# A looped gate network and fourteen experts on eight cores: fewer semaphores in the loop, sums begun at its end, weights and tail in other places

## The chip, the cores and the metric

One Trainium2 chip, one program on all 8 of its cores. The time is the device time of the slowest core, in microseconds (us). Engines by their short names: PE (TensorE, matmuls; PEld its weight loads), DVE (VectorE), ACT (ScalarE), POOL (GpSimd), SP (the queue that issues nearly all DMAs).

## The reference, cut to what matters

```python
# layer 0, "cond": a gated recurrence over 1024 steps (batch 2, width 256)
z = sigmoid(x_t @ W_z + h @ U_z + vz);  r = sigmoid(x_t @ W_r + h @ U_r + vr)
hh = tanh(x_t @ W + r * h @ U + vh);    h = (1 - z) * h + z * hh
# layer 0, ffn: softmax gate, top 2 of 14 experts
out = clip(h + sum_top2 w_e * (gelu(h @ w1[e] + b1[e]) @ w2[e] + b2[e]), -100, 100)
x = x + out
# layer 1: y = per-channel normalised mix of x (weight * cond, dnorm = rsqrt(sum w*w + 1e-8))
# then a feed-forward in quantised numbers: weights ternary, activations rounded to 8 bits
# of their row's largest magnitude:  down( silu(gate(q(y))) * up(q(y)) ),  added to x
```

## The kernel before, in words

The recurrence is solved by iteration over whole sequences. Each core takes every fourth token of one batch entry in the end, but computes the states of all 1024 steps, in four blocks of 256 columns (`NBL = 4`). A block's work is numbered by `n`; `b = n % 4` is the block.

- **Start**, `n` 0 to 3: PE multiplies x by the three input weights (Z_, U_, R_). ACT makes sigmoids and tanh, DVE's `enter` puts the sums into `pre`, and a scan (`scan16`) gives first states. `bias(i, gt)` adds the condition's share to a gate's bias (`vb_made`); `low_w` makes the low halves of split weights. The order of both among the other DVE instructions is written by hand.
- **Rough rounds**, `n` 4 to 15: three rounds in 16 bits (`rough_r`, `rough_u`, `rough_z`), scanned into `state16`.
- **A pass** of a hardware loop (`Fori`), `n` 16 to 27: one exact round (`exact_*`, 20 matmuls of 256 columns for each gate and block) and two rounds of differences (`delta_*`, 6 matmuls). DVE does `take`, `edge`, `scan`, `change` and `low_part`; ACT does `gate`, `high_part`, `kept`. At its end `verdict` decides from two sums on PE (`p_flag`) whether another pass is needed; with these inputs one pass is run. `next_limit` loads the number of further passes on each of the three engines. The states go to `hT_hi`, `hT_lo`, `hT_all`, for two token tiles of 128.
- **Experts**: `logits`, a softmax and top 2 on DVE in small instructions, then for each expert `up` (24 matmuls, two halves), `hidden` on ACT (Gelu), `hidden_low` on DVE, `down` (24 matmuls), `accumulate` on DVE. ACT's `high` and DVE's `low` split each expert's weights into two 16-bit parts, `low(e, 1)` one expert ahead and `low(e, 0)` three. `magnitudes` (three reduces of 128x2048), `weight_scales` and nine `ternary` instructions prepare the last layer's weights between the experts on DVE.
- **Last layer**: the mix, a chain of small instructions for the scale of each row (`x_chain`), rounding, transposes, gate and up products, Silu, `products`, `steps` (largest magnitude, its inverse), `integers`, transposes, the last product, and the store.

All order between engines and within DVE is by hand-written semaphores. One DVE instruction that reads what the one before wrote waits on a semaphore which that one increments. At the end of a pass every semaphore is counted down by its own instruction.

Of the kernel before, what the change touches and what calls it, by code (L numbers as in the profile page):

```python
# [57 lines left out]
def build(nc, a):  # L58
    ctx = ExitStack()
    with ctx:  # L60
        def sb(name, shape, dt=F32):
# [104 lines left out]
        msum, dnorm, x_max, x_step, x_inv, x_scale, g_step, u_step, h_max, h_step, h_inv, d_step = (  # L166
            cut(room, 8344 + NT * i, NT) for i in range(12))
# [20 lines left out]
        def p_dn(e, t):  # L188
# [10 lines left out]
            "r_pre", "u_pre", "z_pre", "r_in", "zu_in", "rg_s", "cand_s", "zg_s", "zt_s", "keep_s",  # L199
            "q_s", "h_s", "first_h", "d_rh_s", "d_h_s", "rh32_s", "taken_s", "edge_s", "scanned", "zs_s",  # L200
            "hi_s", "masked", "u_masked", "early_states", "late_states", "hT_made", "hT_low", "lo_r", "lo_z", "lo_u", "early_hi", "early_lo",
            "moved_s", "worst_s", "worst_summed", "far_s", "far_made", "far_summed", "limit_pe", "limit_act", "limit_dve",
            "loop_done",
            "hT_hi_made", "hi_made", "lo_made", "gelu_made", "hid32_made", "logits_made", "gchain", "ex_asked", "ex_made",
# [3 lines left out]
            "hh_made", "h_chain", "hr_made", "hq_made", "hqT_made", "hqT_copied", "hqT_last", "down_mm", "out_made")}  # L208
# [4 lines left out]
        ld_e = [ctx.enter_context(nc.semaphore(f"ld_e{e}")) for e in range(NE)]  # L213

# [47 lines left out]
        def _(pool):  # L262
# [27 lines left out]
            g.tensor_tensor(dnorm[:], msum[:], mhalf[:], ALU.pow).then_inc(s["dnorm_made"], 1)  # L290

        @block.tensor
        def _(pe):
# [46 lines left out]
            def exact_r(n):  # L340
                bank_free(R_, n)
                project(R_, n)
                pe.wait_ge(s["first_h"], n - FIRST + 1)
                products(R_, n, u_hi, before(n))
                pe.wait_ge(s["u_lo_made"], 1)
                products(R_, n, u_lo, before(n)).then_inc(s["r_pre"], 1)

            def exact_z(n):
# [4 lines left out]
                products(Z_, n, u_lo, before(n)).then_inc(s["z_pre"], 1)  # L353

            def exact_u(n):
# [5 lines left out]
                products(U_, n, u_lo, rh_kept[:, n % NBL]).then_inc(s["u_pre"], 1)  # L361

            def delta_r(n):
# [3 lines left out]
                products(R_, n, u_hi, d_h[:, n // NBL % 2, n % NBL]).then_inc(s["r_pre"], 1)  # L367

            def delta_z(n):
                bank_free(Z_, n)  # L370
                inject(Z_, n, ident_in, (0, 1))
                products(Z_, n, u_hi, d_h[:, n // NBL % 2, n % NBL]).then_inc(s["z_pre"], 1)

            def delta_u(n):
# [3 lines left out]
                products(U_, n, u_hi, d_rh[:, n % 2]).then_inc(s["u_pre"], 1)  # L378
# [43 lines left out]
            pe.sem_inc(s["hT_low"], NT)  # L422
            bodies = pe.alloc_register("bodies_pe")
            pe.reg_mov(bodies, MAX_BODIES)
            with pe.Fori(0, bodies):
                pe.wait_ge(s["hT_low"], NT)
                pe.sem_inc(s["hT_low"], -NT)
                for n in range(FIRST, DELTA):
# [15 lines left out]
                mm(p_flag[:, 0:1], ones[:], moved_5[:, NBL:NBL + 1], start=True, stop=True, skip_group_check=True).then_inc(s["worst_summed"], 1)  # L444
                delta_u(END - 1)

                pe.wait_ge(s["hT_low"], 1)
                logits(0)
                pe.wait_ge(s["far_made"], 1)
                mm(p_flag[0:1, 2:5], far[:, 2:3], ones[:, 0:3], start=True, stop=True, skip_group_check=True).then_inc(s["far_summed"], 1)  # L450
# [14 lines left out]
            def up(e, half):  # L465
                if half == 0 and e > 1:
                    pe.wait_ge(s["lo_made"], done_at[e, 0])
                if e > 1:
                    pe.wait_ge(s["hid32_made"], 2 * (e - 2) + half + 1)
# [839 lines left out]
```

## Time and profile before

| | us |
|---|---|
| median of 3 runs | 245.91 (245.48 to 246.25) |
| the profiled execution | 246.99 |
| its span, slowest core (6) | 245.5 |
| spans of the other cores | 241.5 to 243.8 |

The span is from the first to the last instruction of a core; 1.49 us of the profiled execution lie outside it. A row of the timeline gives start, length, engine, line and operation, the count of merged instructions, and in brackets the engine's idle time just before, with what ended it. Lines are those of the kernel before.

### The profile page before, as it was taken

The numbers are of one execution on the slowest core, as the hardware profiler recorded it, in microseconds if no ns is written. First come the engines' busy times: TensorE is split into PE (matmuls) and PEld (weight loads), VectorE is DVE, ScalarE is ACT, GpSimd is POOL, SyncE is SP. The second block draws the span as 40 slices with busy tenths as digits, with TensorE's granted clock in tenths as the row PEclk, the third lists the DMA queues.
The fourth block names the chain that finished last, engine by engine and source line by source line (L and its number), as shares of the span: only waits on it lengthen the run. The fifth ranks groups of instructions, "written<-read, shape, count | busy, mean of one in ns | idle before, by whom it ended". The sixth has DMA issues, their size and how long they took to land.

```text
span 245.5 us, 4556 instructions; the slowest of 8 cores (241.5 to 245.5 us)
## 1 busy us (share of the span) xinstructions
PE 185.5 (76%) x1385; PEld 140.1 (57%) x1386; DVE 198.3 (81%) x362; ACT 164.1 (67%) x309; POOL 7.5 (3%) x21
## 2 busy tenths in 40 slices
PE   0256799998999877746349798999887978674744
PEld 0243466667888634423147687888776876442222
DVE  0477779999989999999945768688999999976392
ACT  2247878887888887755659887789876776601730
POOL 5000000000000000000003020000000000000000
PEclk9999999999999999999858999999999999979775
DMA  4999940000291000000006995545000000000001
GB/s 122 302 302 350 344 155 0 4 0 0 92 352 75 1 0 0 3 0 0 1 0 200 266 371 196 171 171 175 3 0 0 3 1 4 0 0 0 0 0 45
DMA packets 4515, 22.77 MB, mean 93 GB/s; under 512 B 894, under 2 KB 1292, under 8 KB 2316
## 3 DMA queue, kind: packets, MB, share of 16 engines
q1 hardware_dynamic: 4348, 22.47, 27.2%
q8 instruction: 12, 0.20, 0.4%
q14 instruction: 11, 0.09, 0.1%
q10 hardware_dynamic: 144, 0.01, 0.0%
HBM read 22.21 MB, written 0.26 MB: 92 GB/s over the span
## 4 chain that ended last, share of the span: by engine, by line
PE 41%; DVE 22%; issue 16%; ACT 14%; DMA 4%; DVEq 1%; ACTq 0%; SPq 0%; PEld 0%; PEldq 0%
PE bank L303 18%; PE bank L486 9%; PE bank L473 7%; DVE w_split_sb L1088 4%; DMA head<-in_first 4%; ACT room L725 3%; PE bank L298 3%; ACT w_split_sb L715 2%; ACT room L630 2%; DVE room L1084 2%; DVE room L938 2%; DVE room L1013 1%; DVE room L944 1%; PE bank L546 1%; DVE room L1158 1%
## 5 line engine op out<-in xcount | busy, mean ns | idle before, releaser
L486 PE MATMUL bank<-w_split_sb,room 128*128 128x256 f16 x336 | 40.5, 279 | 10.3 <-DVE w_split_sb L1088 8.3
L486 PEld LDWEIGHTS bank<-w_split_sb,room 128*128 128x128 f16 x336 | 33.0, 100 | 16.8 <-issue 12.3
L630 ACT ACTIVATE room<-bank,vb_act 128x256 f32<-128x256 f32 x72 | 30.2, 475 | 14.7 <-PE bank L303 14.5
L303 PE MATMUL bank<-parts 128*128 128x256 f16 x192 | 28.9, 308 | 14.2 <-ACT parts L580 8.5
L473 PE MATMUL bank<-hT_hi,w_split_sb 128*128 128x256 f16 x224 | 34.8, 280 | 0.3 <-ACT room L728 0.3
L725 ACT ACTIVATE room<-bank,b_sb 128x256 f32<-128x256 f32 x56 | 23.3, 466 | 15.7 <-DVE room L1084 7.9
L303 PEld LDWEIGHTS bank<-parts 128*128 128x128 f16 x192 | 20.4, 109 | 19.3 <-issue 15.4
L303 PE MATMUL bank<-room,parts 128*128 128x256 f16 x144 | 21.5, 272 | 8.0 <-DVE room L1018 8.0
L298 PE MATMUL bank<-pre,ident_in 128*128 128x512 f16 x72 | 23.8, 385 | 4.4 <-DVE room L944 4.4
L473 PEld LDWEIGHTS bank<-hT_hi,w_split_sb 128*128 128x128 f16 x224 | 22.4, 101 | 3.5 <-issue 0.5
L303 PEld LDWEIGHTS bank<-room,parts 128*128 128x128 f16 x144 | 13.4, 97 | 17.9 <-issue 11.7
L1084 DVE TENSOR_TENSOR room<-room 128x1024 f16<-128x1024 f32 x14 | 17.1, 1222 | 7.9 <-ACT room L728 7.8
L303 PE MATMUL bank<-state,parts 128*128 128x256 f16 x160 | 23.3, 277 | 0.0
L473 PE MATMUL bank<-hT_lo,w_split_sb 128*128 128x256 f16 x112 | 21.9, 278 | 0.0
L857 DVE TENSOR_TENSOR_SCAN state<-keep,taken 128x515 f16<-128x515 f16 x16 | 19.6, 1228 | 0.2
L1088 DVE SCALAR_TENSOR_TENSOR w_split_sb<-main,w_split_sb 128x1024 f16<-128x1024 f32 x16 | 19.2, 1220 | 0.4 <-ACT w_split_sb L715 0.2
L728 ACT ACTIVATE room<-room 128x512 f16<-128x512 f32 x28 | 17.7, 632 | 2.6
L303 PEld LDWEIGHTS bank<-state,parts 128*128 128x128 f16 x160 | 15.9, 99 | 5.0 <-issue 0.6
L715 ACT ACTIVATE w_split_sb<-main 128x1024 f16<-128x1024 f32 x16 | 16.3, 1042 | 0.0
L938 DVE TENSOR_TENSOR_SCAN room<-room 128x515 f32<-128x515 f32 x12 | 14.7, 1228 | 0.8
L1158 DVE SCALAR_TENSOR_TENSOR room<-bank,room 128x256 f32<-128x256 f32 x28 | 12.3, 479 | 1.8 <-PE bank L486 1.6
L473 PEld LDWEIGHTS bank<-hT_lo,w_split_sb 128*128 128x128 f16 x112 | 11.2, 100 | 1.5
(185 smaller groups left out, 281.9 us busy)
## 6 DMA issues: line engine op xcount, KB each, us to landing
main<-in_w SPq DMA_DIRECT2D x10, 1024.0 KB, 12.9
head<-in_w SPq DMA_DIRECT2D x4, 1024.0 KB, 9.0
head<-in_first SPq DMA_DIRECT2D x2, 768.0 KB, 9.9
head<-in_first SPq DMA_DIRECT2D x2, 512.0 KB, 8.9
pre<-in_wgT SPq DMA_DIRECT2D x1, 1024.0 KB, 13.1
pre<-in_wuT SPq DMA_DIRECT2D x1, 1024.0 KB, 14.5
pre<-in_wdT SPq DMA_DIRECT2D x1, 1024.0 KB, 16.3
head<-in_uw SPq DMA_DIRECT2D x1, 768.0 KB, 13.0
```

What stands on the lines that cost most here:

```text
L298: mm(sums(gt, n)[:], weights[:], pre[:, part, gt, n % NBL], start=(part == pieces[0]), stop=True, skip_group_check=True)
L303: last = mm(sum_m(gt, n, m), weights[:, gt, k, m * P:(m + 1) * P], values[:, k], start=(first and k + m == 0), stop=True, skip_group_check ...
L473: last = mm(p_up[e % 2][half][:, f % 2 * TOK:(f % 2 + 1) * TOK], w1_part(e, part)[:, k, f * P:(f + 1) * P], states[:, k], start=(i + k == ...
L486: last = mm(p_dn(e, t), values[:, e % 2, f, t * P:(t + 1) * P], w2_part(e, part)[:, f], start=(i + f == 0), stop=(i == 2 and f == KF - 1), ...
L630: last = A(values[:, n % of, m], sum_m(gt, n, m), ACT.Tanh, bias=vb_act[:, gt * KD + m:gt * KD + m + 1], scale=0.5 / SUM_SCALE)
L715: A(w_part(e, which, 0), w_raw(e, which), ACT.Copy, scale=W_SCALE).then_inc(s["hi_made"], 1)
L725: A(hid[:, f], p_up[e % 2][half][:, f % 2 * TOK:(f % 2 + 1) * TOK], ACT.Gelu, bias=b1_sb[:, e, f:f + 1], scale=1.0 / PRE_SCALE).then_inc(s ...
L728: A(hid_hi[:, e % 2, 2 * half:2 * half + 2], hid[:, 2 * half:2 * half + 2], ACT.Copy).then_inc(s["hid32_made"], 1)
L857: V.tensor_tensor_scan(flat(state16[:, n % NBL])[:, 0:SPAN], flat(keep16[:, n % 3])[:, 0:SPAN], flat(taken16[:, n % 2])[:, 0:SPAN], 0.0, A ...
L938: V.tensor_tensor_scan(flat(state32[:, n % NBL])[:, 0:SPAN], flat(keep[:, n % 3])[:, 0:SPAN], flat(taken[:, n % 2])[:, 0:SPAN], 0.0, ALU.m ...
L1084: V.tensor_tensor(hid_lo[:, e % 2], hid, hid_hi[:, e % 2], ALU.subtract).then_inc(s["hid_made"], 1)
L1088: V.scalar_tensor_tensor(out=w_part(e, which, 1), in0=w_raw(e, which), scalar=W_SCALE, in1=w_part(e, which, 0), op0=ALU.mult, op1=ALU.subt ...
```

## The change

1. **Start.** `low_w(1)` and `low_w(2)` go behind the scans of blocks 0 and 1; `bias(2, R_)` goes ahead of `enter(U_, 0)`. PE waits for it only before the R_ product of block 1, not before all three.
2. **Last rough round.** It is scanned into `state32`. `state16` is then made by four ACT copies (`first_states`), two at the head of each pass behind the load of ACT's table and two behind the first gates. Four such copies at the end of a pass go. ACT's warm-up at the head asks for Exp instead of Tanh, and the load for Exp behind the loop goes.
3. **Semaphores of the pass.** `r_pre`, `z_pre`, `u_pre` become one (`sums_made`), ACT's results for DVE one (`gates_made`), and DVE's on itself one (`own`). Some waits that others imply go, and most of the instructions that count down.
4. **End of a pass.** The second `p_flag` matmul goes ahead of the logits. Behind `logits(0)` PE does the first token tile's share of `up` for experts 0 and 1 (48 matmuls of 128 columns, inside the loop). The second tile's share, 48 more, follows `logits(1)`, which waits for `hT_made` alone. Before, 48 matmuls of 256 columns did both.
5. **Last layer's weights.** `magnitudes` at experts 3, 4, 5 (before 5, 6, 7); scales at 6 (8); `ternary` at 6 to 10 (8 to 12).
6. **Tail.** Two of the small instructions ahead of the first rounding go (POOL makes a floor beforehand). Silu's table is asked for ahead of it. Product, magnitude and rounding of the hidden values go by halves of 512 columns, shared between ACT and DVE.

```diff
@@ start
-                if n == 1:
-                    pe.wait_ge(s["vb_made"], 3)
+                    if (n, gt) == (1, R_):
+                        pe.wait_ge(s["vb_made"], 3)
-            low_w(1, U_)
             dve.wait_ge(s["edges_made"], 9)
+                if n == 0:
+                    bias(2, R_)
                 enter(U_, n).then_inc(s["zu_in"], 1)
                 scan16(n, "h_s")
-                    bias(2, R_)
-                    low_w(2, R_)
                     masked_sum()
+                    low_w(1, U_)
+                if n == 1:
+                    low_w(2, R_)
@@ states of the last rough round
+                states = state16 if n < LAST_ROUGH else state32
-                A(warm[:, 2:3], warm[:, 0:1], ACT.Tanh)
+                A(warm[:, 2:3], warm[:, 0:1], ACT.Exp)
+                first_states(0)
+                first_states(1)
                 for n in range(FIRST, DELTA):
                     exact_r(n)
+                    if n - FIRST < 2:
+                        first_states(n - FIRST + 2)
-                for b in range(NBL):
-                    A(state16[:, b, :, 0:BL + 1], state32[:, b, :, 0:BL + 1], ACT.Copy, scale=S_SCALE / 2).then_inc(s["first_h"], 1)
-            A(warm[:, 3:4], warm[:, 0:1], ACT.Exp)
@@ semaphores of the pass
             def take(n):
-                dve.wait_ge(s["keep_s"], n - FIRST + 1)
-                dve.wait_ge(s["cand_s"], n + 1)
+                dve.wait_ge(s["gates_made"], with_u(n))
             def scan(n):
-                if n % NBL == 0:
-                    dve.wait_ge(s["masked"], 2 + (n - FIRST) // NBL)
-                dve.wait_ge(s["taken_s"], n + 1)
-                dve.wait_ge(s["edge_s"], n + 1)
+                settled()
             def change(n):
-                dve.wait_ge(s["scanned"], (n - NBL - FIRST + 1))
@@ end of a pass
                 delta_u(END - 1)
+                pe.wait_ge(s["far_made"], 1)
+                mm(p_flag[0:1, 2:5], far[:, 2:3], ones[:, 0:3], ...).then_inc(s["flag_summed"], 1)
                 pe.wait_ge(s["hT_low"], 1)
                 logits(0)
-                pe.wait_ge(s["far_made"], 1)
-                mm(p_flag[0:1, 2:5], far[:, 2:3], ones[:, 0:3], ...).then_inc(s["far_summed"], 1)
+                for e in range(2):
+                    up_of_half(e, 0, 0)
+                    up_of_half(e, 1, 0)
@@ behind the loop
-            pe.wait_ge(s["hT_low"], NT)
+            pe.wait_ge(s["hT_made"], NT)
             logits(1).then_inc(s["logits_made"], 1)
-            up(0, 0)
-            up(0, 1)
-            up(1, 0)
-            up(1, 1)
+            pe.wait_ge(s["hT_low"], NT)
+            for e in range(2):
+                for half in range(2):
+                    up_of_half(e, half, 1).then_inc(s["up_made"], 1)
@@ last layer's weights
-                if e in (5, 6, 7):
+                if e in (3, 4, 5):
-                if e == 8:
+                if e == 6:
                     weight_scales()
-                if 8 <= e <= 12:
+                if 6 <= e <= 10:
@@ tail, DVE
-            products(0)
-            steps(0)
-            products(1)
-            integers(0)
-            steps(1)
+            product(0, 0)
+            largest(0, 0)
+            product(0, 1)
+            largest(0, 1)
+            steps(0)
+            product(1, 0)
+            largest(1, 0)
+            for half in range(2):
+                dve.wait_ge(s["hr_made"], half + 1)
+                integers(0, half)
+            product(1, 1)
+            largest(1, 1)
+            steps(1)
```

`up_of_half(e, half, t)` is `up(e, half)` for the 128 tokens of tile `t` alone; `largest(t, half)` is the reduce of 512 columns that `steps` did over 1024.

## Rows read from the trace of the kernel before

**Rows 1.** The page's summary: busy us, share of span, instructions.
```profile
PE 185.5 (76%) x1385; PEld 140.1 (57%) x1386; DVE 198.3 (81%) x362; ACT 164.1 (67%) x309; POOL 7.5 (3%) x21
```
**Rows 2.** Timeline of the start: start us, length, engine, line [idle before].
```profile
19.24 0.13 DVE L797 TENSOR_TENSOR vb<-bank,small 128x2 f32<-128x2 f32 x1
19.87 2.72 PE L303 MATMUL bank<-parts 128*128 128x256 f16 x12 [3.32 <-DVE vb_in L802]
...
27.63 2.72 PE L303 MATMUL bank<-parts 128*128 128x256 f16 x12 [1.36 <-ACT parts L596]
```
**Rows 3.** Timeline at the head of the pass.
```profile
57.72 1.28 ACT L678 ACT_TABLE_LOAD   x1
...
58.37 1.04 PE L303 MATMUL bank<-state,parts 128*128 128x256 f16 x8
...
126.19 2.18 ACT L701 ACTIVATE state<-room 128x514 f16<-128x514 f32 x4
```
**Rows 4.** Timeline of DVE in a difference round.
```profile
100.44 0.17 DVE L845 COPY room<-room 128x2 f32<-128x2 f32 x1
100.71 1.23 DVE L938 TENSOR_TENSOR_SCAN room<-room 128x515 f32<-128x515 f32 x1
```
**Rows 5.** One line's instructions: the sequencers' own at the pass's end.
```profile
L454 PEldq EVENT_SEMAPHORE  x3: 51/51/51, 123.3 to 123.6; - x3
```
```profile
L1058 DVEq EVENT_SEMAPHORE  x5: 21/21/21, 126.8 to 127.1; - x5
```
```profile
L217 PEldq TENSOR_LOAD <-limit x1: 488/488/488, 124.4 to 124.4; - x1
```
**Rows 6.** Timeline from the end of the pass to the first expert.
```profile
122.86 1.00 PE L416 MATMUL bank<-gwT,hT_all 128*128 128x14 f32 x4 [1.93 <-DVE hT_lo L1039]
...
124.30 1.23 DVE L938 TENSOR_TENSOR_SCAN room<-room 128x515 f32<-128x515 f32 x1
...
126.95 1.01 PE L416 MATMUL bank<-gwT,hT_all 128*128 128x14 f32 x4 [2.97 <-DVE hT_lo L1053]
...
129.01 0.19 DVE L1092 TENSOR_SCALAR room<-bank 128x28 f32<-128x28 f32 x1 [2.20 <-DVEq L218]
...
136.00 2.78 PE L486 MATMUL bank<-w_split_sb,room 128*128 128x256 f16 x24 [1.24 <-DVE room L1084]
```
**Rows 7.** Timeline: eight matmuls of 128 columns, at full and at half clock.
```profile
236.20 0.61 PE L554 MATMUL bank<-ident_bf,main 128*128 128x128 bf16 x8 [3.90 <-DVE main L1230]
...
239.51 1.01 PE L554 MATMUL bank<-ident_bf,main 128*128 128x128 bf16 x8 [0.23 <-DVE main L1230]
```
**Rows 8.** Timeline of the experts: DVE, and the last of PE.
```profile
163.32 1.22 DVE L1084 TENSOR_TENSOR room<-room 128x1024 f16<-128x1024 f32 x1 [0.96 <-ACT room L728]
...
171.97 0.87 DVE L1158 SCALAR_TENSOR_TENSOR room<-bank,room 128x256 f32<-128x256 f32 x2
...
178.35 0.87 DVE L1158 SCALAR_TENSOR_TENSOR room<-bank,room 128x256 f32<-128x256 f32 x2
...
204.91 0.87 DVE L1158 SCALAR_TENSOR_TENSOR room<-bank,room 128x256 f32<-128x256 f32 x2
```
```profile
216.47 4.38 PE L486 MATMUL bank<-w_split_sb,room 128*128 128x256 f16 x24 [2.81 <-DVE w_split_sb L1088]
```
**Rows 9.** Windows: width, busy by engine, granted clock, DMA share, GB/s.
```profile
100.00:120.00 20.00, 11.16 (x70) 6.40 (x70) 18.95 (x34) 13.05 (x29) 0.00 (x0) 1.00 0.00 1
```
**Rows 10.** The same windows for cores 6 and 7 (granted clock ahead of DMA share).
```profile
214.00:220.00 6.00, 3.53 (x18) 2.52 (x19) 4.56 (x7) 0.00 (x0) 0.00 (x0) 0.72 0.00 0
```
```profile
214.00:220.00 6.00, 4.86 (x32) 3.63 (x32) 4.57 (x11) 0.00 (x0) 0.00 (x0) 1.00 0.00 0
```
**Rows 11.** Timeline of the tail.
```profile
228.50 1.28 ACT L762 ACT_TABLE_LOAD   x1 [0.96 <-PE bank L546]
...
234.01 1.24 ACT L765 ACTIVATE main<-main,round_up,room 128x1024 f32<-128x1024 f32 x1 [1.36 <-DVE room L1226]
...
242.91 0.48 DVE L1247 SCALAR_TENSOR_TENSOR main<-bank,room 128x256 f32<-128x256 f32 x1 [1.46 <-PE bank L563]
```

More of the change, by code:

```diff
@@ L422, in _, with up_of_half @@
             pe.sem_inc(s["hT_low"], NT)
+            pe.sem_inc(s["hT_made"], NT)
+            def up_of_half(e, half, t):
+                for f in (2 * half, 2 * half + 1):
+                    at = f % 2 * TOK + t * P
+                    for i, (part, states) in enumerate(((0, hT_hi), (1, hT_hi), (0, hT_lo))):
+                        for k in range(KD):
+                            last = mm(p_up[e][half][:, at:at + P], w1_part(e, part)[:, k, f * P:(f + 1) * P],
+                                      states[:, k, t * P:(t + 1) * P], start=(i + k == 0), stop=(i == 2 and k == KD - 1), skip_group_check=True)
+                return last
             bodies = pe.alloc_register("bodies_pe")
@@ L666, in kept @@
                 act.wait_ge(s["zt_s"], n - FIRST + 1)
-                A(keep[:, n % 3, :, 1:BL + 1], zg[:, n % 3], ACT.Copy, scale=-0.5, bias=0.5).then_inc(s["keep_s"], 1)
+                A(keep[:, n % 3, :, 1:BL + 1], zg[:, n % 3], ACT.Copy, scale=-0.5, bias=0.5).then_inc(s["gates_made"], 1)
             def early_split(i):
@@ L672, in early_split, with first_states @@
                 A(w_part(e, which, 0), w_raw(e, which), ACT.Copy, scale=W_SCALE).then_inc(s["early_hi"], 1)
+            def first_states(b):
+                act.wait_ge(s["rough_states"], b + 1)
+                A(state16[:, b, :, 0:BL + 1], state32[:, b, :, 0:BL + 1], ACT.Copy, scale=S_SCALE / 2).then_inc(s["first_h"], 1)
             bodies = act.alloc_register("bodies_act")
@@ L750, in _ @@
                     high(e + 2, 0)
-            act.wait_ge(s["x_chain"], NT + 4)
+            A(warm[:, 3:4], warm[:, 0:1], ACT.Silu)
+            act.wait_ge(s["x_chain"], NT + 2)
             act.wait_ge(s["pool_chain"], 5)
@@ L762, in _, with turned @@
                     A(sg[:, t, half * 512:(half + 1) * 512], p_ffn_gate[t][half][:], ACT.Silu, scale=g_step[:, t:t + 1]).then_inc(s["sg_made"], 1)
-            act.wait_ge(s["h_chain"], 3)
-            A(hr[:, 0], sg[:, 0], ACT.Identity, bias=round_up[:], scale=h_inv[:, 0:1]).then_inc(s["hr_made"], 1)
-            for n in range(2 * NT - 1):
+            def turned(n):
                 t, half = n // 2, n % 2
@@ L770, in _ @@
                   ACT.Copy).then_inc(s["hqT_copied"], 1)
+            for t, half in ((0, 0), (0, 1), (1, 1)):
+                c = slice(half * 512, (half + 1) * 512)
+                act.wait_ge(s["h_chain"], 5 * t + 5)
+                A(hr[:, t, c], sg[:, t, c], ACT.Identity, bias=round_up[:], scale=h_inv[:, t:t + 1]).then_inc(s["hr_made"], 1)
+                if (t, half) == (0, 1):
+                    for n in range(2):
+                        turned(n)
+            turned(2)
         @block.vector
@@ new lines, in take, with edge32 @@
+                    counted(V.tensor_tensor(taken[:, n % 2, :, 1:RES], taken[:, n % 2, :, 1:RES],
+                                            real[:].unsqueeze(1).broadcast_to([P, KD, EDGE]), ALU.mult))
+            def edge32(n):
+                b = n % NBL
+                if b:
+                    counted(V.tensor_copy(taken[:, n % 2, :, 0:1], state32[:, b - 1, :, BL:BL + 1]))
+                else:
+                    counted(V.memset(taken[:, n % 2, :, 0:1], 0.0))
+            def scan(n):
+                settled()
+                scan_ = V.tensor_tensor_scan(flat(state32[:, n % NBL])[:, 0:SPAN], flat(keep[:, n % 3])[:, 0:SPAN],
+                                             flat(taken[:, n % 2])[:, 0:SPAN], 0.0, ALU.mult, ALU.add)
+                if n == LAST + 1:
+                    scan_.then_inc(s["early_states"], 1)
+                elif n == END - 1:
+                    scan_.then_inc(s["late_states"], 1)
+                else:
+                    counted(scan_)
@@ L1242, in _ @@
+            integers(1, 1)
             dve.wait_ge(s["hqT_made"], 2 * NT)
```

238 lines of the change are left out of this document (126 added, 112 removed).

## The prediction

> **What bounds the kernel now.** I read the page's summary first: no engine is busy all the time, DVE is at 81% and PE at 76% [rows 1], so the bound changes from stage to stage and each part of the change has to be priced in its own stage. The chain of waits, read in order of time, names them: the start hangs on one small DVE result; the rough rounds and the exact round are PE without a gap; the difference rounds are DVE, busy 18.95 of 20 us [rows 9]; the turn from the pass to the experts is a relay between ACT, DVE and PE; the experts are PE's up to expert 4 and DVE's from expert 5 on; the tail is a relay again. The timeline of each stage gives the terms below.
>
> **Start: -2.6.** PE stood 3.32 us for the R_ bias [rows 2], which DVE made behind a scan, two `enter`s and a `low_w`. In the new order DVE reaches that bias at about 16.85 (one `low_w`, one `enter` and the scan less ahead of it) instead of 19.24 [rows 2]. ACT's copy into `pre` then starts at 17.5 instead of 19.87, and since PE no longer waits for it with Z_ and U_, ACT finds block 1's sums ready. Followed through ACT's fixed list of instructions with their measured lengths, PE's last block of the start at 25.0 (27.63 before) [rows 2]. The two `low_w` (0.6 us of DVE each) fall into idle time: DVE waited some 3 us for ACT in this stretch. Without that cover they cost 1.2. The inputs are not late: no ACT instruction here waited for one after 13 us.
>
> **Head of the pass: +1.5.** PE needs the first block's `state16` at 58.37 [rows 3]. Before, a DVE scan wrote it long ahead. Now it comes from an ACT copy that stands behind the table load (57.72, 1.28 us) and the warm-up (0.2). It starts near 59.2, takes 0.62 (four took 2.18, so 0.52 each in a row) [rows 3], and PE goes on at 59.9. PE is dense from there to the end of the exact round, so nothing absorbs the 1.5 us. Queued behind the waiting PE instruction are all the round's sums, and ACT's gates, then DVE's last `low_part` wait for those. The three other copies fall into ACT's idle time: it has some 0.5 us to spare in each block. Bounds: 0 if DVE's small slack took it up (it has 0.46 us in the last exact block, so at least 1.0 remains), 2.1 if the second copy went first too.
>
> **Semaphores in the pass: 0.** The gaps between DVE instructions in a difference round are those where an instruction needs what the one before it wrote: 0.10 us from the edge copy's end to the scan's start [rows 4]. That wait stays. The waits that go were satisfied long before and passed while the engine was still at work: all of DVE's idle time in 20 us is 1.05 [rows 9], and the waits that stay explain it. At the end of the pass DVE has eleven count-downs fewer, at 0.075 each [rows 5]. That opens DVE some 1 us earlier behind the loop, but it then waits for the logits, next. Bounds: 0, and the case in which each removed wait costs its own time (a rival below).
>
> **End of the pass: -0.15, and then +1.3.** The flag's matmul no longer stands behind `logits(0)`, so the last scan starts 0.65 earlier than 124.30, and `hT_all` is ready 0.65 earlier too. But `logits(1)` is now queued behind 48 matmuls of 128 columns. Eight such took 0.61 at full and 1.01 at half clock, the last one's drain of 0.24 in each, which makes 0.055 and 0.11 apiece [rows 7]. PE starts them at 123.95, at half clock; before, the clock was back 3 to 4 us after dense work began, so I take 23 at half and 25 at full clock: 2.5 + 1.4, until 127.8. Then PE's sequencer has eight count-downs of 0.13 and the load of 0.49 to do [rows 5], about 2 us with the branch. It works ahead of the array (it counted down at 123.3 while matmuls of 122.86 and later still ran [rows 5, 6]), so 0.2 to 0.3 of it shows. `logits(1)` runs from 128.1 to 128.7, and DVE's first step of the softmax is at 128.85 against 129.01 [rows 6]: the gain of the scan and of the shorter exit is eaten by the new queue. ACT's table for Gelu still loads behind the exponentials, so `hidden(0)` moves by the same 0.15. Bounds: -0.4 (all at full clock) and +3.25 (a rival).
>
> The second tile's 48 matmuls then end near 131.4, while `down(0)` waits until 135.85 for DVE's `hidden_low(0)`, which moves only with ACT. PE idles 4.5 us, where it had idled 1.24 [rows 6]. In the trace of before, `down(13)` came after 2.81 idle, met a low clock (0.72 in mean over the 6 us around it, so half for a part of them) and took 4.38, where a `down` at full clock takes 2.78 [rows 6, 8, 10]. I expect `down(0)` to do the same, +1.6. Some 0.3 of it is slack, since PE waited again before the next sums. Behind `down(0)` are `up(2)`, `down(1)`, the gates' transposes and ACT's copy of them, and all of that chain is late.
>
> On these 128-column matmuls the Trainium skill ("TensorE: Matmul & The Clock Gate", section "Back-to-back issue gap") says that a stream of load and matmul pairs sustains about 81 ns at 128 columns, since the weight load counts too. The trace here shows 55 for the transposes [rows 7]. By the page's figure the 25 at full clock would cost 0.65 more, as an estimate, and the sum would be 244.4. The same skill's page "ScalarE: Activation LUTs", section "Table sets: the hidden batching unit", lists tanh in the set whose anchor is exp; no trace here shows it, and the one load at the head of the pass rests on it.
>
> **Last layer's weights: 0, and the clock -1.6 on a core that had it low.** DVE's period per expert with a reduce of magnitudes is 6.38 [rows 8], against PE's 5.24 (two sets of 24 at 2.62). Moving the reduces two experts up fills two idle times of 0.96 [rows 8], -1.9. DVE is then the bound from expert 3: seven periods (3 of 6.38, one of 7.27 with the scales, 3 of 6.52) from 161.5 bring `accumulate(10)` to 207.5 instead of 204.91 [rows 8]. Before, five periods took 32.94 from 171.97. The last three experts, now without ternaries, are a chain: `down(11)` 2.62, the first half of `up(13)` and its ACT work, `hidden_low` and `low`, together 9.8 from 206.5. `down(13)` thus starts at 216.3, against 216.47 [rows 8]. What was gained early comes back as latency. But PE's idle time ahead of it falls from 2.81 to about 1.9, and I take the clock to hold there: 2.78 instead of 4.38. In the profiled execution four cores had a mean of 0.72 in that stretch, like core 6, and four had 1.00, like core 7 [rows 10].
>
> **Tail: -1.45.** Two small DVE instructions less, 0.27 apart: -0.5. Silu's load (1.28) leaves the path [rows 11]: the first Silu moves from 229.80 to 228.0. The up product that DVE also needs comes only at 228.8, so DVE starts 1.8 earlier at 228.85 and loses part of it to the extra reduces and waits of the halves (product, reduce, clamp: 0.1 between each). The inverse is at 232.6, ACT's rounding at 232.7 instead of 234.01 [rows 11]. For the second tile DVE's own list (product, reduce, rounding of one half, integers by halves) ends near 238.1 and 238.4 for the two halves, where the whole ended at 239.4. With transposes, copy and product behind it, the last DVE instruction is at 241.45, not 242.91 [rows 11]. Bounds: -0.5 (if halves give back all of the table's load) and -2.1.
>
> **The sum.** -2.6 + 1.5 + 0 - 0.15 + 1.3 + 0 - 1.6 - 1.45 = -3.0 on the profiled execution: 246.99 - 3.0 = 244.0. That execution is 1.1 above the median of the runs, and its slowest core had the low clock at `down(13)`, as half of the cores had. For the median I count half of that term: 245.91 - 2.2 = **243.7**.
>
> **Rivals.**
> - *The clock holds at `down(0)`.* For it: cores differ in when it falls [rows 10]. Against it: before `down(13)` a shorter idle time was enough. -1.3: **242.4**, chance 0.12.
> - *Narrow matmuls are paced by the weight load.* Between 55 ns and the 109 of a 256-column one, those 25 cost up to 1.35 more ahead of the logits. **245.0** at the upper end, chance 0.10.
>   The Trainium skill's 81 ns (same page and section as above) would be halfway.
> - *The start's gain does not arrive.* PE has the next block's sums early, but the rough rounds are paced by DVE, 19.9 us busy in 20, and if its two `low_w` push its list back, the 2.6 are lost there. For it: DVE's near full load. Against it: its idle time before 30 us. **246.3**, chance 0.12.
> - *Slower: PE becomes the bound at the end of the pass.* If the clock stays low through all 48 (5.3 us), the exit's 2.0 us lie open, and `logits(1)` takes 1.0, the softmax starts 3.25 late instead of 0.15 early. Everything behind waits for it. It decides from about 1.5 us of extra delay. **247.1**, chance 0.12.
> - *Removed waits were real time.* 32 of DVE's waits in the pass go; at 0.075 each [rows 5] in series that is 2.4. Against it: DVE's idle total [rows 9]. **241.3**, chance 0.09.
>
> **How the numbers follow.** Forecast 243.7, chance 0.45, its own range 242.8 to 244.7. A measurement of this kernel can tell about 0.3% (0.74 us) from no change. Faster: 0.45 + 0.12 + 0.10 + 0.09 = 0.76; the lost start is the same, 0.12; the pass's end is slower, 0.12. The range takes in all but that last: 241.3 to 246.4.
>
> **What would show it.** PE's last block of the start near 25.0; a PE gap of 1.5 us at the head of the pass, ended by an ACT copy; unchanged 0.10 before each scan; the softmax's first DVE instruction no earlier relative to the last scan than before; a clock of 0.50 in `down(0)` after more than 4 us idle; DVE without idle time from expert 3 to 10; `down(13)` in 2.8; no table load among the Silus. I am wrong if the order of the first blocks still waits on DVE, if a second table load shows at the head of the pass, or if the logits are over 1.5 us later.

## The result, and the profile after

The changed kernel is slower. Its median is 249.49 us (248.99 to 249.63, 4 runs), beside 245.97 us (245.48 to 246.25, 4 runs) of the kernel before: a ratio of 1.0142, 95% interval 1.012 to 1.0163, where 243.7 was forecast. The profiled execution took 249.63, its slowest core (6) a span of 248.1. The table follows both profiled executions from stage to stage, by the medians over the eight cores:

| us, median of the cores | before | after | moved by |
|---|---|---|---|
| PE's last block of the start | 26.14 | 23.62 | -2.5 |
| first exact sums | 56.61 | 55.62 | -1.0 |
| last scan of the pass | 122.53 | 120.72 | -1.8 |
| first Gelu | 129.77 | 131.09 | +1.3 |
| `down(0)` starts | 134.25 | 135.56 | +1.3 |
| `down(0)` takes | 2.78 | 4.66 | |
| `down(13)` starts | 214.69 | 218.10 | +3.4 |
| the last DVE instruction starts | 240.48 | 242.03 | +1.6 |

Up to the last scan the change brings 1.8 us. Then it loses 3.1 between that scan and the first Gelu and 2.1 more in the experts, and what follows, `down(13)` and the tail, gives 1.8 back. The cores differ by 6 us, much of it because their inputs land at different times (the second one between 8.0 and 12.2 us in these profiles). On core 6 of the changed kernel it landed late, which hides the gain of the start there; that is why the table goes by medians.

The page's summary of the changed kernel, to be held against [rows 1], has busy times within 1.5 us of those before. So the loss is not in added work; it is in waiting and in clock.

```profile
PE 185.6 (75%) x1434; PEld 141.5 (57%) x1434; DVE 197.6 (80%) x367; ACT 164.9 (66%) x311; POOL 7.9 (3%) x23
```

The timeline of core 6, in the order of the stages, first PE at the start [rows 2] and then ACT and PE at the head of the pass [rows 3]:

```profile
18.26 2.72 PE L322 MATMUL bank<-parts 128*128 128x256 f16 x12
22.86 2.72 PE L322 MATMUL bank<-parts 128*128 128x256 f16 x12 [1.87 <-ACT parts L632]
26.97 2.72 PE L322 MATMUL bank<-parts 128*128 128x256 f16 x12 [1.39 <-ACT parts L632]
```
```profile
57.05 1.28 ACT L719 ACT_TABLE_LOAD   x1
58.34 0.20 ACT L719 ACTIVATE warm<-warm 128x1 f32<-128x1 f32 x1
58.45 1.14 ACT L713 ACTIVATE state<-room 128x514 f16<-128x514 f32 x2
```
```profile
56.84 1.47 PE L322 MATMUL bank<-parts 128*128 128x256 f16 x12 [0.51 <-PEq L461]
59.21 1.03 PE L322 MATMUL bank<-state,parts 128*128 128x256 f16 x8 [0.90 <-ACT state L713]
```

The 3.32 us in which PE stood for the bias are gone. At the head of the pass PE now waits 0.90 us for `first_states(0)`, which stands behind the table load, as forecast. The gap between the edge copy's end and the scan, 0.10 before [rows 4], stayed (0.11):

```profile
101.28 0.16 DVE L1008 COPY room<-room 128x2 f32<-128x2 f32 x1
101.55 1.23 DVE L1015 TENSOR_TENSOR_SCAN room<-room 128x515 f32<-128x515 f32 x1
```

The end of the pass, to be held against [rows 6]: PE, DVE, then ACT. Of the 48 early matmuls (L451) only the first and the last rows stand here.

```profile
123.68 1.00 PE L436 MATMUL bank<-gwT,hT_all 128*128 128x14 f32 x4
124.53 0.59 PE L451 MATMUL bank<-hT_hi,w_split_sb 128*128 128x128 f16 x4
...
128.96 0.63 PE L451 MATMUL bank<-hT_hi,w_split_sb 128*128 128x128 f16 x4
129.39 0.42 PE L451 MATMUL bank<-hT_lo,w_split_sb 128*128 128x128 f16 x2
130.19 0.59 PE L436 MATMUL bank<-gwT,hT_all 128*128 128x14 f32 x4 [0.38 <-issue]
...
139.15 4.80 PE L522 MATMUL bank<-w_split_sb,room 128*128 128x256 f16 x24 [5.68 <-DVE room L1156]
```
```profile
124.32 1.23 DVE L1015 TENSOR_TENSOR_SCAN room<-room 128x515 f32<-128x515 f32 x1
...
130.89 0.19 DVE L1164 TENSOR_SCALAR room<-bank 128x28 f32<-128x28 f32 x1 [4.06 <-PE bank L436]
```
```profile
131.75 1.28 ACT L774 ACT_TABLE_LOAD   x1 [5.44 <-DVE room L1166]
133.04 0.23 ACT L774 ACTIVATE room<-room 128x28 f32<-128x28 f32 x1
133.28 1.28 ACT L775 ACT_TABLE_LOAD   x1
134.58 0.20 ACT L775 ACTIVATE warm<-warm 128x1 f32<-128x1 f32 x1
134.69 0.82 ACT L767 ACTIVATE room<-bank,b_sb 128x256 f32<-128x256 f32 x2
```

Read the last three fences as one relay. The softmax's first DVE instruction comes 6.57 us behind the last scan's start (130.89 against 124.32), where it came 4.71 behind it [rows 6]. Then ACT, idle for 5.44 us, loads a table first, 1.28 us in which everyone waits for it. In the kernel before, these two rows of ACT stood further apart, and the load was over when the differences came:

```profile
128.39 1.28 ACT L731 ACT_TABLE_LOAD   x1
129.68 0.20 ACT L731 ACTIVATE warm<-warm 128x1 f32<-128x1 f32 x1
129.88 0.23 ACT L734 ACTIVATE room<-room 128x28 f32<-128x28 f32 x1
```

1.86 for the softmax and 1.28 for the load are the 3.14 us that core 6 lost between its last scan and its first Gelu. The windows of the same stretch (width, busy time of PE, PEld, DVE, ACT and POOL, then the granted clock) say why the 48 took 5.1 us on core 6, and why `down(0)` took 4.80:

```profile
122.00:124.00 2.00, 0.51 (x4) 0.46 (x4) 1.84 (x8) 0.69 (x2) 0.00 (x0) 0.71 0.00 0
124.00:126.00 2.00, 2.00 (x19) 2.00 (x19) 1.89 (x7) 0.36 (x1) 0.00 (x0) 0.50 0.00 0
126.00:128.00 2.00, 2.00 (x21) 2.00 (x20) 0.50 (x2) 0.31 (x1) 0.00 (x0) 0.50 0.04 8
128.00:130.00 2.00, 1.80 (x17) 1.54 (x15) 0.00 (x0) 0.00 (x0) 1.43 (x3) 0.58 0.02 8
...
134.00:136.00 2.00, 0.00 (x0) 0.00 (x0) 1.27 (x8) 1.90 (x5) 0.00 (x0) 1.00 1.05 295
136.00:138.00 2.00, 0.00 (x0) 0.00 (x0) 0.36 (x2) 1.91 (x5) 0.00 (x0) 0.62 1.00 266
138.00:140.00 2.00, 0.85 (x5) 0.62 (x6) 1.66 (x5) 1.46 (x3) 0.00 (x0) 0.50 0.94 274
140.00:142.00 2.00, 2.00 (x11) 1.40 (x10) 1.65 (x4) 1.88 (x4) 0.00 (x0) 0.50 1.00 418
```

The clock fell in the small gaps of the last blocks, before the early matmuls began, and on core 6 stayed at half (1.2 GHz) until nearly all 48 were through. The cores differ in this: between 26 (core 2) and 46 (cores 4 and 6) of the 48 were at half pace. Yet the softmax starts 6.40 to 6.58 us behind the last scan's start on all of them. On core 2 the 48 were through 1.1 us earlier behind the scan, and then PE's idle time ahead of `logits(1)` was 1.34 us instead of 0.38:

```profile
125.50 0.59 PE L436 MATMUL bank<-gwT,hT_all 128*128 128x14 f32 x4 [1.34 <-PEq L232]
```

That is the loop's exit on PE's sequencer (PEq): count-downs, a load and a branch. Slow matmuls cover it, quick ones leave it open.

The clock fell again in the 5.68 us idle ahead of `down(0)`. At the end of the experts and at the end of the tail, against [rows 8, 11]:

```profile
221.97 2.78 PE L522 MATMUL bank<-w_split_sb,room 128*128 128x256 f16 x24 [2.10 <-DVE w_split_sb L1160]
```
```profile
245.54 0.48 DVE L1333 SCALAR_TENSOR_TENSOR main<-bank,room 128x256 f32<-128x256 f32 x1 [1.46 <-PE bank L599]
```

From the last `accumulate` to the last DVE instruction the medians are 21.8 us before and 19.7 after. Core 6 has 20.5 (225.00 to 245.54) against 21.9. Silu's load has left the path: the first Silu comes 2.6 us behind the first rounding, where it came 4.4 behind it.

### The profile page after: what moved, and what is told of

Read it like the earlier page. It is cut to its first block, busy times and chain, and to the rows that moved or that the text cites. A ratio compares the mean times of both kernels' runs of the same rounds, so it can differ in the third digit from the quotient of the medians.

```text
span 248.1 us, 4632 instructions; the slowest of 8 cores (241.8 to 248.1 us)
## 1 busy us (share of the span) xinstructions
PE 185.6 (75%) x1434; PEld 141.5 (57%) x1434; DVE 197.6 (80%) x367; ACT 164.9 (66%) x311; POOL 7.9 (3%) x23
## 4 chain that ended last, share of the span: by engine, by line
PE 38%; DVE 25%; ACT 16%; issue 15%; DMA 4%; DVEq 1%; ACTq 0%; SPq 0%
PE bank L322 15%; PE bank L522 8%; PE bank L509 6%; DMA head<-in_first 4%; ACT room L767 4%; ACT w_split_sb L757 4%; PE bank L317 3%; DVE w_split_sb L1160 3%; DVE room L1015 3%; DVE room L1156 2%; PE bank L451 2%; DVE room L1099 2%; DVE room L1094 2%; ACT room L666 1%; DVE room L1027 1%
## 5 line engine op out<-in xcount | busy, mean ns | idle before, releaser
L522 PE MATMUL bank<-w_split_sb,room 128*128 128x256 f16 x336 | 41.0, 281 | 15.2 <-DVE w_split_sb L1160 8.9
L509 PE MATMUL bank<-hT_hi,w_split_sb 128*128 128x256 f16 x192 | 28.8, 273 | 0.0
L509 PEld LDWEIGHTS bank<-hT_hi,w_split_sb 128*128 128x128 f16 x192 | 18.7, 98 | 2.2
L509 PE MATMUL bank<-hT_lo,w_split_sb 128*128 128x256 f16 x96 | 18.3, 273 | 0.0
L909 DVE TENSOR_TENSOR_SCAN state<-keep,taken 128x515 f16<-128x515 f16 x12 | 14.7, 1227 | 0.0
L1230 DVE SCALAR_TENSOR_TENSOR room<-bank,room 128x256 f32<-128x256 f32 x28 | 12.2, 476 | 1.4 <-PE bank L522 1.2
L317 PEld LDWEIGHTS bank<-pre,ident_in 128*128 128x128 f16 x72 | 6.7, 100 | 6.7 <-issue 6.0
```

What stands on the lines that cost most here:

```text
L317: mm(sums(gt, n)[:], weights[:], pre[:, part, gt, n % NBL], start=(part == pieces[0]), stop=True, skip_group_check=True)
L509: last = mm(p_up[e % 2][half][:, f % 2 * TOK:(f % 2 + 1) * TOK], w1_part(e, part)[:, k, f * P:(f + 1) * P], states[:, k], start=(i + k == ...
L522: last = mm(p_dn(e, t), values[:, e % 2, f, t * P:(t + 1) * P], w2_part(e, part)[:, f], start=(i + f == 0), stop=(i == 2 and f == KF - 1), ...
L909: V.tensor_tensor_scan(flat(states[:, n % NBL])[:, 0:SPAN], flat(keep16[:, n % 3])[:, 0:SPAN], flat(taken16[:, n % 2])[:, 0:SPAN], 0.0, AL ...
```

## The experiments

Three suspects follow from these rows: the early matmuls in the pass's exit at half clock, the uncovered table load, and the low clock in `down(0)`. Their rivals are the other parts: the first states, the earlier weights, the semaphores. Two measures are given: the ratio to the kernel before with its interval, from medians of the slowest core, and, less noisy, how much the mean span of all cores over all compared runs differs from that of the kernel before in the same batch. By that second measure the changed kernel is at +2.2 (245.3 against 243.15 of the one profiled execution before). The kernel before had medians of 246.91 to 247.33 us in the batches below, not 245.97, so kernels of different batches are better compared by these two measures than by their microseconds.

**Without the early sums.** The 48 and 48 matmuls become 48 of 256 columns again, behind the loop.

```diff
-                for e in range(2):
-                    up_of_half(e, 0, 0)
-                    up_of_half(e, 1, 0)
...
-                    up_of_half(e, half, 1).then_inc(s["up_made"], 1)
+                    up_whole(e, half).then_inc(s["up_made"], 1)
```

> The changed kernel with the sums of experts 0 and 1 back behind logits(1), as 48 matmuls of 256 columns; all else as changed. Theory 1 (the turn from the pass to the experts is what costs: 48 matmuls at half clock and PE's exit from the loop ahead of logits(1), then down(0) at half clock after a long idle time): from the last scan to the first Gelu 10.4 falls back to about 6.6 to 7.2 us, down(0) lasts 2.8 and not 4.7, the whole goes from 249.5 to about 244.5. Theory 2 (the inputs landed later, 12.2 against 10.4 us on the slowest core, and that is the rise): no change, 249.5. Theory 3 (the last layer's weights at experts 3 to 5 make DVE late): at most 1 us less.

Measured: 246.0 us, ratio 0.998 (0.9955 to 1.0005), mean span -1.25. `down(0)` is back at 2.78 on seven of eight cores. It is 3.5 us better than the changed kernel and yet 1.5 short of what was expected (by the ratios, 4.0 better and 1.0 short). From the last scan to the first Gelu it takes 7.88 us instead of 10.36, where 6.6 to 7.2 was expected. What was missing stands in ACT's timeline of this kernel:

```profile
126.34 1.28 ACT L780 ACT_TABLE_LOAD   x1 [2.93 <-DVE room L1172]
127.63 0.23 ACT L780 ACTIVATE room<-room 128x28 f32<-128x28 f32 x1
```

The table load is on the path here too; it has nothing to do with the early sums.

**The idle time ahead of `down(0)` filled.** 36 matmuls of 256 columns that nobody reads (`filler`), behind the second tile's sums.

```diff
+            filler(36, hT_hi[:, 0])
             for e in range(NE):
                 down(e)
```

> The changed kernel with 36 added matmuls of 256 columns into a free bank ahead of down(0), 3.9 us of work that nobody uses, in the 4.4 us in which PE idles. Theory 1: down(0) starts where it did and lasts 2.8 instead of 4.7, and the stretch to down(13) gets some 1.7 shorter: 247.8. Were the clock no cause: the same 249.5, or slower if the added work ends late.

Measured: 247.75, ratio 1.0056 (1.0016 to 1.0095), mean span +0.84. All eight cores had `down(0)` at 2.78 instead of 4.66, and the time fell by 1.7 (the mean span by 1.4): the low clock in `down(0)` and its price are confirmed.

**The gaps of the last blocks filled.** Six such matmuls behind each of the last blocks' sums, 12 before the flag's, so that the early ones find the full clock.

> The changed kernel with added matmuls into a free bank in PE's idle times of the last difference round (6 behind each block's Z_ sums, 12 ahead of the flag's second matmul), so that the clock is full when the 48 early matmuls begin. Theory 1: they take 2.7 instead of 5.1 us, the first Gelu comes 2.5 earlier, 247.0; the clock at down(0) stays low. If the early sums cost for another reason than the clock (the exit, the weight loads): less than 1 us gained. The added ones may delay the block's own sums by up to 0.3 each.

Measured: 248.8, ratio 1.0113 (1.0054 to 1.0172), mean span +2.31, where 247.0 was expected. On six cores the clock was 1.00 and the 48 took 2.7 us; on two it fell all the same, and 35 and 37 of the 48 were at half pace. The first Gelu came 9.55 us behind the last scan on the six (10.7 on the two), only 0.8 earlier than in the changed kernel. PE, DVE and POOL of core 6 show where the rest went:

```profile
123.64 0.59 PE L436 MATMUL bank<-gwT,hT_all 128*128 128x14 f32 x4 [1.37 <-PEq L232]
```
```profile
124.35 0.19 DVE L1171 TENSOR_SCALAR room<-bank 128x28 f32<-128x28 f32 x1 [2.18 <-PE bank L436]
124.64 0.18 DVE L1172 TENSOR_REDUCE room<-room 128x2 f32<-128x28 f32 x1
124.93 1.25 DVE L1173 TENSOR_TENSOR room<-room 128x28 f32<-128x28 f32 x1
```
```profile
124.86 1.27 POOL L299 TENSOR_TENSOR room<-mix_rows,cond_bc 128x512 f32<-128x512 f32 x1
```

PE's sequencer needs its count-downs, the load and the branch at the loop's end. While slow matmuls were running it did most of that behind them (0.38 us open); behind quick ones 1.37 us of idle time show. And the subtraction of 28 columns took 1.25 instead of 0.19. It started 0.07 behind an operation of POOL on two tensors and ended at 126.18, 0.05 behind that one's end. Earlier logits had moved it beside POOL's operation; in the changed kernel the softmax starts when that one is over.

**The first states as before.** The last rough round scans into `state16` again, and the four ACT copies go back to the pass's end.

> The changed kernel with the last rough round scanned into 16-bit states again and the four ACT copies at the end of the pass; no copies at its head. By the prediction's step the PE gap of about 1.5 us at the head of the pass goes: 248.0. The copies at the end lie under PE's early sums and cost nothing. If the gap were absorbed by slack later on: 249.5.

Measured: 249.68, ratio 1.0131 (1.0102 to 1.0161), mean span +2.52: no change, where 248.0 was expected. The mechanism is there all the same: from PE's last start block to the first exact sums it takes 30.9 us instead of 32.0, and the last scan is 0.8 earlier. In this profile it was lost again in the experts: `down(13)` ran at half clock on six of eight cores (4.31 in the median, against 2.78).

**The dummy exponential given back.** This is the one line behind the loop that the change took out.

```diff
+            A(warm[:, 3:4], warm[:, 0:1], ACT.Exp)
             act.wait_ge(s["ld_small"], 16 * 7)
             act.wait_ge(s["ex_asked"], 1)
```

> The changed kernel with one line given back: the dummy exponential behind the loop, ahead of ScalarE's wait for the gates' differences. Theory (an uncovered table load): in the changed kernel the load of the exponential's table, 1.28 us, stands between the differences and the exponential, and gelu(0) waits for both; given back, it runs while TensorE does the 48 early matmuls, the last scan to gelu(0) falls from 10.4 to about 9.1 us and the time by 1.3, to 248.2. Rival (the load is hidden under hidden(0)'s sums anyway, and only TensorE's 48 slow matmuls count): within 0.3 of the changed kernel, 249.5.

Measured: 249.17, ratio 1.0093 (1.0066 to 1.0119), mean span +1.41. Last scan to first Gelu: 9.09 instead of 10.36 in the median, shorter by the length of one load. The rows of core 6:

```profile
124.12 1.28 ACT L772 ACT_TABLE_LOAD   x1 [0.70 <-ACTq L232]
125.42 0.20 ACT L772 ACTIVATE warm<-warm 128x1 f32<-128x1 f32 x1
128.88 0.23 ACT L775 ACTIVATE room<-room 128x28 f32<-128x28 f32 x1 [3.26 <-DVE room L1167]
```
```profile
217.96 4.45 PE L522 MATMUL bank<-w_split_sb,room 128*128 128x256 f16 x24 [2.10 <-DVE w_split_sb L1161]
```

The median of the runs, 249.17, is the rival's number (within 0.3 of 249.5), though against the kernel before in its own batch the ratio fell by 0.5% and the mean span by 0.8 us. Part of the gain can have gone at `down(13)`: six of eight cores had it at half clock in this profile, three of eight in that of the changed kernel. The idle time ahead of it is 2.10 in both profiles, to the hundredth: the same wait lets the clock fall in one execution and core and not in another.

**Both: no early sums, and the dummy exponential.**

> The changed kernel without the early sums and with the dummy exponential behind the loop. Theory: the end of the pass is then that of the kernel before except for its semaphores; last scan to gelu(0) about 6.6 to 7.2 us where it was 7.9 without the early sums alone; the time 1.0 to 1.3 below that kernel's 246.0, so 244.7 to 245.0, a gain of 0.4 to 0.5% over the kernel before. Rival (the 7.9 has another cause, the semaphore counters or a slower operation): no change, 246.0.

Measured: 243.89, ratio 0.9882 (0.9858 to 0.9905), mean span -2.87. Last scan to first Gelu is 6.60 us, on every core within 0.03; `down(0)` takes 2.78. The two causes together are worth 5 us of mean span and 5.6 of the median (6.4 by the ratios). The dummy exponential is worth 1.6 us of mean span here (-1.25 to -2.87, two batches), a little more than its own 1.28, and 0.8 in the kernel with the early sums.

The turn is also 0.65 shorter than the 7.25 us of the kernel before. There the softmax started 4.71 us behind the last scan, when DVE's own exit from the loop was through [rows 6]; here it starts 4.06 behind it, again at the end of DVE's exit, which has fewer count-downs:

```profile
124.19 0.19 DVE L1171 TENSOR_SCALAR room<-bank 128x28 f32<-128x28 f32 x1 [1.55 <-DVEq L232]
```

**The same with the last layer's weights where they were.**

```diff
-                if e in (3, 4, 5):
+                if e in (5, 6, 7):
...
-                if 6 <= e <= 10:
+                if 8 <= e <= 12:
```

> The kernel of the run above with the last layer's weights made where the kernel before makes them on VectorE, from expert 5 on instead of 3. Theory (the earlier place delays the weights of the experts after it): down(0) to down(13) falls from 81.6 back to 80.4 us, and the time by about 1.2 against the run above, to 243.6. Rival (the placement is worth nothing, and the 1.2 lies in the clock at the start of the experts): within 0.4 of the run above. A second rival: the gain in the experts appears, but down(13) falls to half clock again and gives 1 back.

Measured: 243.57, ratio 0.9864 (0.9834 to 0.9895), mean span -2.88 against -2.87. From `down(0)` to `down(13)` 80.7 instead of 81.2 us, and nothing of it reaches the end: the theory fell. The placement is worth nothing that these runs can tell, as the prediction had it. The second rival stands beside this: `down(13)` was at half clock on six of eight cores here and on five there.

**The start alone, on the kernel before.**

> The kernel before with the reordered start alone: the wait for the products' biases moved ahead of the third gate's products, and VectorE's low parts of the weights behind the first diffs. Theory: the last start block of TensorE ends 2.5 us earlier (26.1 to 23.6) and the whole follows, 243.5. Rival (the loop's first exact sums wait for something that isn't moved, or a shift of the weights' arrival later eats it): 245 to 246.

Measured: 244.25, ratio 0.9895 (0.9871 to 0.9918), mean span -2.57. The last start block of PE is at 23.9 instead of 26.1 and the whole kernel follows: the price was -2.6.

**The idle time ahead of `down(13)` filled,** in the changed kernel with the dummy exponential; 16 matmuls.

> The changed kernel with the dummy exponential given back and, ahead of TensorE's wait for the last expert's weights, 16 matmuls into a free bank whose result nobody reads. Theory: the 1.28 us that the table load gave back at gelu(0) were lost again at down(13), which ran 4.45 us on most cores where the changed kernel had 2.78; with the idle time ahead of it filled, down(13) takes 2.78 us on all cores and the time is 249.17 less 1.3 to 1.6, so 247.6 to 247.9. Rival (the clock at down(13) isn't set by that idle time, or the fillers delay it): 249.2 or more.

Measured: 248.08, ratio 1.0012 (0.9979 to 1.0045), mean span +0.32. That is 1.1 us less than without them in the median and in the mean span (2.0 by the ratios). Six cores had 2.78. Two (2 and 3) ran 3.33 in `down(12)` and `down(13)` alike, at a mean clock of 0.91, and were the slowest; the idle time ahead of `down(13)` doesn't explain that, and the cause is open.

**Early sums at full clock.** The dummy exponential, the gaps of the last blocks filled, and the 36 ahead of `down(0)`.

> The changed kernel with the dummy exponential given back, small matmuls that nobody reads in TensorE's gaps over the last blocks of the pass, so that the 48 early ones find the full clock (2.7 us instead of 5.1), and 36 more ahead of down(0). Theory: even at the full clock the early sums stand on the way to the second logits, and with TensorE's exit, 1.5 us, behind them the last scan to gelu(0) is 7.5 to 8.5 us, more than the 6.6 without early sums; down(0) at 2.78; time 245.5 to 247. Rival (the early sums are a gain once the clock is full): last scan to gelu(0) under 6.6 us, time under 243.9, that of the kernel without them.

Measured: 246.46, ratio 0.9977 (0.9938 to 1.0015), mean span -1.23. Six cores have 8.28 us from last scan to first Gelu. On the other two, 35 of the 48 were at half pace in spite of the fillers, and it is 9.47. PE, then DVE and POOL of core 4:

```profile
125.53 0.28 PE L451 MATMUL bank<-hT_lo,w_split_sb 128*128 128x128 f16 x2
127.17 0.59 PE L436 MATMUL bank<-gwT,hT_all 128*128 128x14 f32 x4 [1.37 <-PEq L232]
```
```profile
128.46 1.24 DVE L1175 TENSOR_TENSOR room<-room 128x28 f32<-128x28 f32 x1
```
```profile
128.38 1.27 POOL L299 TENSOR_TENSOR room<-mix_rows,cond_bc 128x512 f32<-128x512 f32 x1
```

With the clock at full, the turn is still 1.7 us longer than the 6.60 without the early sums. Of these, 0.66 are the later logits: the softmax starts 4.72 us behind the last scan instead of 4.06. The other 1.05 are the subtraction beside POOL (1.24 instead of 0.19), a collision of times; no run moved POOL's operation. `logits(1)` comes 4.0 us behind the last scan's start (127.17; the scan is at 123.16), without them 2.1 (on core 6 at 122.25; the scan at 120.13), when PE's exit lies under ACT's copy of `hT_all`. DVE's own exit hides most of that difference:

```profile
122.25 1.01 PE L436 MATMUL bank<-gwT,hT_all 128*128 128x14 f32 x4 [1.76 <-ACT hT_all L750]
```

They save nothing either: the first Gelu waits for the softmax's exponential and the table behind it, and the first sums are there before.

**What is worth keeping.** Start, semaphores and tail of the change; early sums out, dummy exponential in, weights and first states as before.

> The changed kernel without its early sums, with the dummy exponential behind the loop, the last layer's weights from expert 5 on and the first states as before: left of the change are the start, the semaphores and the tail. Theory: the first states cost 1.1 us at the head of the pass in the change, so the first exact sums come 31 instead of 32 us behind the start, and the time is 0.5 to 1 below the 243.6 of the same kernel with the changed first states: 242.6 to 243.1. Rival: as in the run that gave the first states back alone, the gain in the pass is lost again at down(13): 243.6.

Measured: 243.52, ratio 0.9827 (0.9762 to 0.9891), mean span -4.08. Against the same kernel with the changed first states (-2.88, another batch) that is 1.2 less: the head of the pass pays here. The first exact sums come 30.7 us behind PE's last start block instead of 32.0. Some of that goes back at the turn, 7.12 us instead of 6.60, since ACT makes the four copies ahead of the exponential's load. The median of the runs, 243.52 after 243.57, hardly shows the gain.

**And 16 matmuls ahead of `down(13)`.**

> The kernel of the run above with 16 matmuls that nobody reads ahead of TensorE's wait for the last expert's weights. Theory: down(13) at 2.78 us on all cores instead of 4.0 to 4.5 on most, time 1.3 below the run above, 241.3 to 241.8. Rival (the slowest core's end is set by something else, or the fillers run into down(13)): within 0.4 of the run above.

Measured: 242.78, ratio 0.9814 (0.9768 to 0.986), mean span -4.37. All cores had 2.78 in `down(13)`. Yet three cores ran `down(0)` at half clock, 4.45, two of them the slowest ones; the gain of 0.7 lies between the theory's 1.3 and the rival's 0.4, and the intervals overlap. It has the lowest time of all the kernels here, some 1.9% below the one before.

## Why the prediction was wrong, step by step

- **Start, -2.6: right.** -2.5 in the profile's median, -2.57 alone on the kernel before. The rival that the gain is lost is refuted.
- **Head of the pass, +1.5: right.** PE's last start block to the first exact sums grew from 30.5 to 32.0; giving the states back took 1.1 of it off.
- **Semaphores, 0: right** inside the pass, so far as the runs tell. From the first exact sums to the last scan it took 65.1 instead of 65.9 us. 0.65 of that was forecast in the next step, for the flag's matmul moved ahead of `logits(0)`; the gap of 0.10 stayed. At the pass's end DVE's shorter exit is hidden in the changed kernel, as forecast, but once the early sums are out it brings 0.65 us. No kernel with the semaphores alone was run.
- **"End of the pass: -0.15": this step failed,** by 2.6 us, in two halves. It had the softmax 0.5 us later behind the last scan than before; it came 1.9 later. It took 23 of the 48 matmuls at half clock, because in the trace of before the clock had come back 3 to 4 us into dense work, and let 0.2 to 0.3 us of PE's exit show. On core 6, 46 ran at half, 0.107 each, so that the 48 took 5.1 us and not 3.9. On core 2, 26 ran at half, nearly as forecast, and then the exit stood open for 1.34 us. Either way `logits(1)` was late, and at full clock the exit shows 1.37. This is the rival "PE becomes the bound at the end of the pass" in its mechanism, at about half its price, since slow matmuls cover most of the exit. The other half is the removed dummy exponential, a term that the step put at nothing. The prediction wrote that "ACT's table for Gelu still loads behind the exponentials" and let the load at the head of the pass stand for the exponential too. It doesn't: a load comes again behind the loop, 1.28 us, right where all wait for ACT. No rival had it.
- **`down(0)`, +1.6 less 0.3: right in kind, somewhat small.** 4.66 against 2.78 in the median, 1.9, and filling the idle time gave 1.4 (mean span) to 1.7 (median) back.
- **Last layer's weights, 0: right** within what the pair that differs in it alone can tell (the way from `down(0)` to `down(13)` is 0.5 longer with it).
- **The clock at `down(13)`, -1.6 on a core that had it low: half right.** It was full on the slowest core and on five of eight, against four of eight before. But the shorter idle time doesn't hold it: at the same 2.10 it was lost on six of eight in another kernel. That the slowest core had it was luck.
- **Tail, -1.45: about right.** 21.8 to 19.7 in the medians, 21.9 to 20.5 on core 6. Kernels that share this tail showed 19.7 to 21.2.
- **Narrow matmuls paced by the weight load: refuted.** Pairs of load and matmul at 128 columns came at 0.055 us apiece at full clock (2.7 us for 48) and at 0.107 at half. The Trainium skill's 81 ns for that width (TensorE: Matmul & The Clock Gate, "Back-to-back issue gap") disagrees with both rows here.

The medians of the last DVE instruction moved by +1.6, where about -2.2 was forecast, a miss of 3.8. 2.6 of it are the failed step, 0.8 lie in the experts, and 0.4 are spread. The runs' median moved by 2 us more than the profiled cores' median. A median of the slowest core also holds how far the cores are apart, and each clock that falls on some cores and not on others pulls them apart; how much of the 2 us that is stays open.

## What to carry to other kernels

Before work is moved ahead of a small result that others wait for, ask what it removes from the path: here the first Gelu waited for the softmax, not for the sums, so sums begun early could only delay it, at any clock. A dummy activation that warms a table is cheap where its engine is idle; take it out only when the new trace shows no load in its place, not because another one asks for a function of the same set. Work put behind sparse stretches is to be priced at half clock throughout, or at full clock with the loop's exit open behind it. For small gains, take the mean over the cores and not the slowest core alone.

## What the runs showed of the hardware

- **A table load repeated behind a loop.** The pass runs its gates on the table loaded at its head by the dummy exponential (L719, the only load in the pass), and yet the exponential behind the loop has a load of its own (L774), with no other load in between. That the loop's end is the reason is a guess that no run tests. The Trainium skill ("ScalarE: Activation LUTs", "What ACT_TABLE_LOAD costs") gives about 1283 ns for the instruction, and every load here took 1.28. It adds about 1.38 for a drain; the rows here show the exponential starting 1.29 behind the load's start, with nothing between.
- **The same wait doesn't always cost the clock.** At the same 2.10 us idle ahead of `down(13)` it fell on three cores of eight in one profile and on six in another; at 2.80 in the kernel before, on four.
- **A loop's exit hides behind slow matmuls.** 0.38 us of PE's exit show behind 48 matmuls at half clock, 1.37 behind the same 48 at full clock, so that making them 2.4 us faster brought the softmax only 1.85 forward.
- **A small DVE operation on two tensors waits for POOL's.** 128x28 took 1.25 us instead of 0.19 when it started just behind a POOL operation on two tensors (128x512, 1.27 us), 0.76 when it started 0.55 into one, and 0.21 when only 0.2 of one was left. In all three it ended 0.03 to 0.05 us behind POOL's. A DVE reduce and a reciprocal on one tensor, beside the same POOL operation, kept their 0.18 and 0.17.
